# Histogram batches of odd chunks dealt to four groups, a 112 by 112 histogram, and a reordered start and tail in a two-layer graph kernel

**Profiler page.** How to read it: one execution, slowest core, us unless ns; L and a number is a source line. 1 busy time by engine, 2 the same in 40 slices (tenths; PEclk the granted TensorE clock), 3 DMA queues, 4 the chain that set the end, 5 groups by cost and what they waited for, 6 DMA issues and landing times.

```text
span 3601.6 us, 52990 instructions
## 1 busy us (share of the span) xinstructions
PE 3108.2 (86%) x15547; PEld 2704.1 (75%) x15547; DVE 2676.4 (74%) x4913; ACT 1012.7 (28%) x605; POOL 2670.7 (74%) x2833
## 2 busy tenths in 40 slices
PE   5899999999999999994059999999999999999900
PEld 5788888888888888883048888888888888888700
DVE  6888888888888888886457767676767677676733
ACT  2122222222222222220123333333333333333310
POOL 7777777777777777775767777777777777777766
PEclk8999999999999999996579999999999999999955
DMA  4222222222222222222122322323232323232321
GB/s 98 44 67 43 66 43 43 66 43 66 43 43 66 43 66 43 54 52 61 36 63 61 102 61 75 87 71 91 61 101 61 101 60 101 61 81 63 68 63 39
DMA packets 128256, 230.12 MB, mean 64 GB/s; under 512 B 62713, under 2 KB 109108, under 8 KB 118501
## 3 DMA queue, kind: packets, MB, share of 16 engines
q0 software_dynamic: 90112, 69.39, 13.6%
q1 hardware_dynamic: 37798, 158.65, 12.2%
q10 hardware_dynamic: 190, 0.59, 0.1%
HBM read 139.31 MB, written 89.11 MB: 63 GB/s over the span
## 4 chain that ended last, share of the span: by engine, by line
PE 19%; DVE 17%; issue 8%; POOL 5%; ACT 3%; DMA 1%; DVEq 0%; ACTq 0%; POOLq 0%
PE ps_c L851 19%; DVE scan L1098 8%; POOL rows_sb L772 5%; DVE rows_sb L1125 3%; DVE rows_sb L1145 3%; ACT node_wide L606 2%; DVE ps_t L1120 1%; DVE gath L1187 1%; ACT ps_t L637 0%; ACT ps_hist L637 0%; POOL gath L701 0%; DVE mask L1134 0%; DVE gath L1151 0%; DMA rows_sb<-scan_rows,end_sb 0%; DVE spread L1330 0%
## 5 line engine op out<-in xcount | busy, mean ns | idle before, releaser
L851 PE MATMUL ps_c<-table,node_wide 128*128 128x480 f32 (+1 forms) x13680 | 2981.2, 378 | 205.0 <-issue 145.8
L851 PEld LDWEIGHTS ps_c<-table,node_wide 128*128 128x128 f32 x13680 | 2561.6, 190 | 579.4 <-issue 151.6
L701 POOL DMA_INDIRECT gath<-c_rows,idx x1292 | 1224.8, 948 | 416.6 <-issue 392.2
L701 POOL DMA_INDIRECT gath<-x_rows,idx x1292 | 1219.8, 944 | 411.6 <-issue 392.9
L606 ACT ACTIVATE node_wide<-rows_sb 128x2560 fp32r<-128x2560 bf16 (+1 forms) x348 | 803.2, 2309 | 2192.9 <-DVE rows_sb L1125 2192.9
L1145 DVE TENSOR_TENSOR rows_sb<-ps_c,mask 128x960 f32<-128x960 f32 (+1 forms) x348 | 394.6, 1134 | 630.8 <-PE ps_c L851 615.1
L1098 DVE TENSOR_TENSOR_SCAN scan<-ps_t,scan,gath 128x64 f32<-128x64 f32 (+1 forms) x2496 | 610.1, 325 | 3.1 <-ACT gath L641 1.8
L1125 DVE TENSOR_TENSOR rows_sb<-ps_t,threshold 128x2560 bf16<-128x2560 int16 (+1 forms) x348 | 510.9, 1468 | 12.1
L1151 DVE TENSOR_REDUCE gath<-rows_sb 128x96 f32<-128x960 f32 (+1 forms) x348 | 395.3, 1136 | 12.0
L1052 DVE TENSOR_TENSOR hot_both<-ps_t,dst_lo 128x1024 bf16<-128x1024 f32 x208 | 251.7, 1210 | 3.5 <-PE ps_hist L838 3.5
L772 POOL DMA_INDIRECT rows_sb<-scan_rows,end_sb x196 | 185.0, 944 | 62.0 <-issue 59.1
(11 more groups left out here) (125 smaller groups left out, 417.4 us busy)
## 6 DMA issues: line engine op xcount, KB each, us to landing
scan_rows<-scan SPq DMA_DIRECT2D x50, 1536.0 KB
spread<-edge_attr SPq DMA_DIRECT2D x24, 1536.0 KB
gath<-c_rows SPq DMA_DIRECT2D x1408, 0.2 KB
gath<-x_rows SPq DMA_DIRECT2D x1408, 0.2 KB
gath<-c_rows,idx POOLq DMA_INDIRECT x1292
gath<-x_rows,idx POOLq DMA_INDIRECT x1292
srcs<-src_key SPq DMA_DIRECT2D x37, 448.0 KB, 4.3
srcs<-src_key SPq DMA_DIRECT2D x12, 416.0 KB, 4.3
```

The source lines that it names most:

```text
L701: pool.indirect_dma_start(gath[:, slot, t * D:(t + 1) * D], None, table, bass.IndirectOffsetOnAxis(ap=idx[:, slot, t:t + 1], axis=0),).the ...
L851: mm = pe.matmul(made if R_OF[j] < R else acc[ring][:, g, :], node_wide[:, ring, j, g, :], table[:, part, j * W_ROW:j * W_ROW + R_OF[j] * ...
```

**Starting point.**

- median of 3 runs: 3600.82 us (3598.87 to 3604.04)
- profiled execution, its own time: 3603.35 us
- profiled execution, span: 3601.6 us
- PE busy: 3108.2 us (86%)
- DVE busy: 2676.4 us (74%)
- POOL busy: 2670.7 us (74%)
- ACT busy: 1012.7 us (28%)
- PE matmul of the picks (L851), 13,680: 2981.2 us
- PE matmul of the histogram (L838), 1,661: 124.0 us
- DVE one-hots of the histogram (L1052, L1055), 208 each: 251.7 and 199.8 us
- POOL gathers of each layer (L701), 1,292: 1224.8 and 1219.8 us

**Computes.**

```python
def layer0(h, theta_w, theta_b, phi_w, phi_b, src, dst):
    phi_all = h @ phi_w.T + phi_b
    diff = h[dst] - h[src]
    e = diff @ theta_w.T + theta_b + phi_all[src]
    out = segment_max(e, dst, num_segments=12500)
    return where(isneginf(out), 0.0, out)

def layer1(node_feat, edge_feat, src, dst, eps):
    m = relu(node_feat[src] + edge_feat)
    return (1.0 + eps[0]) * node_feat + segment_sum(m, dst, num_segments=12500)

x = layernorm(x + layer0(x, ...))
x = layernorm(x + layer1(x, edge_attr_48, src, dst, eps))
```

**Change tried.** The histogram is 112 by 112 instead of 98 by 128. In the first layer an odd chunk's batches are dealt as 2, 2, 2, 2 behind four groups instead of 1, 2, 2, 1, 2 behind five; the first two chunks' and the tail's batches are dealt anew. The first tail chunk of the first layer picks 14 steps on TensorE instead of 8. The last chunk (8 steps) lies at steps 40 to 47 of slot 1, beside the 37-step chunk, with its indices and edges loaded together with that chunk's, and its gathers wait only for the ones before them and not for the scan of the 37-step chunk. At the start the bias loads come ahead of the key loads, and VectorE works the dense products before the chain that makes the keys.

```diff
+    TAIL_OFF = [0, 0, 0, 40]
-    HI = NP // P
+    LOW = 112
+    HI = NP // LOW
-    BATCHES_OF = [(), (0,), (1, 2), (3, 4), (5,), (6, 7), ()]
-    FIRST_BATCHES_OF = [(2, 3, 4), (5, 6), (7, 8, 9), (10, 11), (12, 13), (14, 15), ()]
-    TAIL_BATCHES_OF = [[(), (0, 1), (2, 3), (4, 5, 6, 7)], [(), (8, 9), (10, 11), (12, 13)]]
-    LAST_BATCHES = (14, 15)
+    BATCHES_OF = [[(), (0,), (1, 2), (3, 4), (5,), (6, 7), ()], [(), (0, 1), (2, 3), (4, 5), (6, 7), (), ()]]
+    FIRST_BATCHES_OF = [(2, 3, 4), (5, 6, 7), (8, 9, 10), (11, 12, 13), (14, 15), (), ()]
+    TAIL_BATCHES_OF = [[(), (0, 1), (2, 3), (4,), (5, 6), (7, 8), ()], [(), (9, 10), (11, 12), (13, 14)]]
+    LAST_BATCHES = (15,)
-    TAIL_PICKED = [[8, 8], [PICKED, 8]]
+    TAIL_PICKED = [[PICKED, 8], [PICKED, 8]]
...
+            sp.dma_start(bias[:, 0, :], phi_b.partition_broadcast(P)).then_inc(bias_loaded, 16)
+            sp.dma_start(bias[:, 1, :], theta_b.partition_broadcast(P)).then_inc(bias_loaded, 16)
             for h in range(2):
                 rows = KEY_ROWS * h
                 sp.dma_start(key_src[rows:rows + MAIN + 1, :].bitcast(i32),
...
-            sp.dma_start(bias[:, 0, :], phi_b.partition_broadcast(P)).then_inc(small_loaded, 16)
-            sp.dma_start(bias[:, 1, :], theta_b.partition_broadcast(P)).then_inc(small_loaded, 16)
...
                 load_idx(0, pair, slot, t0, n)
+                if tail_number(pair, slot) == 1:
+                    load_idx(0, *tail_chunks[3])
...
-                pool.wait_ge(idx_loaded[slot], rounds(layer, pair) * 16)
-                if not first:
+                j = tail_number(pair, slot)
+                pool.wait_ge(idx_loaded[slot], rounds(layer, pair) * 16 + (16 if j == 1 else 0))
+                if not first and j != 3:
                     pool.wait_ge(scanned, at(layer, pair, slot) - 1)
...
                 for t in range(n):
-                    mm = pe.matmul(ps_hist[0:HI, 0:P], hot_hi[:, slot, t, :], hot_lo[:, slot, t, :],
+                    mm = pe.matmul(ps_hist[0:HI, 0:LOW], hot_hi[:, slot, t, :], hot_lo[:, slot, t, :],
                                    start=False, stop=last and t == n - 1, skip_group_check=True)
...
-                        for b in BATCHES_OF[i - 1]:
+                        for b in BATCHES_OF[slot][i - 1]:
                             count_batch(pair * (2 * BATCHES) + (slot * BATCHES + b), b % 2, B)
...
+            (keep_products, table_rest and their loop now stand here, ahead of the key chain)
             dve.wait_ge(at_src_loaded, 16)
             dve.tensor_scalar(at_made, at_src, float(ROW_BYTES), None, ALU.mult).then_inc(starts_made, 1)
             (key chain: seven operations of 52 x 896)
-            (keep_products, table_rest and their loop stood here, behind the key chain)
...
-            dve.tensor_scalar(scratch_i, dst_sb[:, :], 7, None, ALU.logical_shift_right).then_inc(prep, 1)
+            dve.tensor_scalar(scratch, dst_sb[:, :], 1.0 / LOW, -(LOW - 1) / (2.0 * LOW), ALU.mult, ALU.add)\
+               .then_inc(prep, 1)
             dve.wait_ge(prep, 6)
-            dve.tensor_copy(dst_hi[:, :], scratch_i).then_inc(prep, 1)
+            dve.tensor_scalar(scratch, scratch, ROUND, None, ALU.add).then_inc(prep, 1)
             dve.wait_ge(prep, 7)
-            dve.tensor_scalar(scratch_i, dst_sb[:, :], 127, None, ALU.bitwise_and).then_inc(prep, 1)
+            dve.tensor_scalar(dst_hi[:, :], scratch, ROUND, None, ALU.subtract).then_inc(prep, 1)
             dve.wait_ge(prep, 8)
-            dve.tensor_copy(dst_lo[:, :], scratch_i).then_inc(prep, 1)
+            dve.scalar_tensor_tensor(out=dst_lo[:, :], in0=dst_hi[:, :], scalar=-float(LOW), in1=dst_sb[:, :],
+                                     op0=ALU.mult, op1=ALU.add).then_inc(prep, 1)
```

More of the change, by code:

```diff
@@ L22, in gnn_resnorm @@
     FROM_X = 32
+    TAIL_OFF = [0, 0, 0, 40]
+    assert TAIL[1] <= TAIL_OFF[3] and TAIL_OFF[3] + TAIL[3] <= T
     assert 0 < TAIL[1] <= T and LAST > MAIN * T and CHUNKS % 2 == 0
@@ L26, in gnn_resnorm @@
     NLAST = N - (P - 1) * K
-    HI = NP // P
+    LOW = 112
+    HI = NP // LOW
+    assert HI * LOW == NP and HI <= P
     B = 8
     BATCHES = T // B
-    BATCHES_OF = [(), (0,), (1, 2), (3, 4), (5,), (6, 7), ()]
-    FIRST_BATCHES_OF = [(2, 3, 4), (5, 6), (7, 8, 9), (10, 11), (12, 13), (14, 15), ()]
-    TAIL_BATCHES_OF = [[(), (0, 1), (2, 3), (4, 5, 6, 7)], [(), (8, 9), (10, 11), (12, 13)]]
-    LAST_BATCHES = (14, 15)
+    BATCHES_OF = [[(), (0,), (1, 2), (3, 4), (5,), (6, 7), ()], [(), (0, 1), (2, 3), (4, 5), (6, 7), (), ()]]
+    FIRST_BATCHES_OF = [(2, 3, 4), (5, 6, 7), (8, 9, 10), (11, 12, 13), (14, 15), (), ()]
+    TAIL_BATCHES_OF = [[(), (0, 1), (2, 3), (4,), (5, 6), (7, 8), ()], [(), (9, 10), (11, 12), (13, 14)]]
+    LAST_BATCHES = (15,)
     TAIL_STEPS = sum(TAIL)
@@ L88, in gnn_resnorm @@
     scan_dram = nc.dram_tensor("scan_rows", [P * STEPS, D], fp32).ap()
-    end_dram = nc.dram_tensor("last_edge", [HI, P], i32).ap()
-    has_dram = nc.dram_tensor("has_edges", [HI, P], fp32).ap()
+    end_dram = nc.dram_tensor("last_edge", [HI, LOW], i32).ap()
+    has_dram = nc.dram_tensor("has_edges", [HI, LOW], fp32).ap()
     c_tiles = c_dram.rearrange("(p k) d -> p k d", k=K)
@@ L153, in gnn_resnorm @@
         dst_lo = sb("dst_lo", [P, STEPS], bf16)
-        hot_both = sb("hot_both", [P, 2 * B * (HI + P) // 2], fp32)
-        hot_lo = hot_both[:, 0:B * P].bitcast(bf16).rearrange("p (s b l) -> p s b l", s=2, b=B)
-        hot_hi = hot_both[:, B * P:B * (P + HI)].bitcast(bf16).rearrange("p (s b l) -> p s b l", s=2, b=B)
+        hot_both = sb("hot_both", [P, 2 * B * (HI + LOW) // 2], fp32)
+        hot_lo = hot_both[:, 0:B * LOW].bitcast(bf16).rearrange("p (s b l) -> p s b l", s=2, b=B)
+        hot_hi = hot_both[:, B * LOW:B * (LOW + HI)].bitcast(bf16).rearrange("p (s b l) -> p s b l", s=2, b=B)
         scratch = hot_both[:, 0:STEPS]
-        scratch_i = scratch.bitcast(i32)
         q_p = hot_both[:, 0:KEY_ROWS * PICKED]
@@ L189, in gnn_resnorm @@
         fix = sb("fix", [P, D], fp32)
-        count, has_h = (diag[0:HI, h, :] for h in range(2))
-        total, end_f = (hot_both[0:HI, h * P:(h + 1) * P] for h in range(2))
-        end_i = lane_i[0:HI, :]
+        count, has_h = (diag[0:HI, h, 0:LOW] for h in range(2))
+        total, end_f = (hot_both[0:HI, h * P:h * P + LOW] for h in range(2))
+        end_i = lane_i[0:HI, 0:LOW]
         row_at = sb("row_at", [1, P], i32)
@@ L221, in gnn_resnorm @@
         dst_loaded = sem("dst_loaded")
+        bias_loaded = sem("bias_loaded")
         small_loaded = sem("small_loaded")
@@ L244, in gnn_resnorm @@
         gathered = [sem(f"gathered{s}") for s in range(2)]
+        last_gathered = sem("last_gathered")
         edge_loaded = [sem(f"edge_loaded{s}") for s in range(2)]
@@ L311, in rows_done @@
         def rows_done(layer, pair, slot):
-            rows_of = [[n - m for n, m in zip(TAIL, TAIL_PICKED[of] + [0, 0])] for of in range(2)]
+            rows_of = [[n - m for n, m in zip(TAIL, TAIL_PICKED[of] + [0, TAIL[3]])] for of in range(2)]
             all_tail = sum(rows_of[0][slot::2])
@@ L360, in picked_from, with chunk_off @@
             return TAIL[1] - TAIL_PICKED[layer][1] if tail_number(pair, slot) == 1 else T - PICKED_OF[layer][slot]
+        def chunk_off(pair, slot):
+            j = tail_number(pair, slot)
+            return 0 if j is None else TAIL_OFF[j]
         PIECES = T * D // BANK
@@ L392, in load_idx @@
             def load_idx(layer, pair, slot, t0, n):
-                sp.dma_start(idx[:, slot, 0:n], src[:, bass.ds(t0, n)]).then_inc(idx_loaded[slot], 16)
+                off = chunk_off(pair, slot)
+                sp.dma_start(idx[:, slot, off:off + n], src[:, bass.ds(t0, n)]).then_inc(idx_loaded[slot], 16)
             load_idx(0, 0, 0, 0, T)
@@ L422, in _, with store @@
             load_idx(0, 0, 1, T, T)
-            def store(slot, t0, n):
-                sp.dma_start(scan_tiles[:, bass.ds(t0 * D, n * D)], scan[:, slot, 0:n * D])\
+            def store(slot, t0, n, off=0):
+                sp.dma_start(scan_tiles[:, bass.ds(t0 * D, n * D)], scan[:, slot, off * D:(off + n) * D])\
                   .then_inc(scan_stored[slot], 16)
@@ L434, in store_last @@
                     sp.wait_ge(scanned, at(layer, pair, slot) + 1)
-                    store(slot, t0, n)
+                    store(slot, t0, n, TAIL_OFF[j])
             def load_srcs(layer, pair, slot):
@@ L502, in _ @@
             sp.dma_start(has_sb[:, :], has_tiles).then_inc(ends_back, 16)
[L504 to L507, removed]
+            sp.wait_ge(scanned, at(0, *tail_chunks[3][:2]) - 1)
+            store(1, *chunks_end[3])
             store_last(0)
@@ L533, in _, with load_tail_edges @@
                         bring_rows(1)
-            for pair, slot, t0, n in tail_chunks:
+            def load_tail_edges(pair, slot, t0, n):
+                off = chunk_off(pair, slot) * D
+                for part in (FULL_LOW, FULL_HIGH):
```

(84 more changed lines are left out.)

23 lines of the change are left out of this document (1 added, 22 removed).

**Estimate beforehand.** The TensorE and VectorE chain was taken to set the time of the eleven looped pairs, GpSimd's gathers running slightly faster. Gains: loop 32, tail -15 + 8.5, second layer 1, start nothing: 26 us, so 3576 us, range 3556 to 3602.

**Effect.** About level: a run takes 0.43% less time than it did.

The changed kernel takes 3586.38 us (median of 5 runs, 3585.77 to 3587.29) against 3601.09 us before on the same chip: the ratio is 0.9957, with a 95% interval of 0.9945 to 0.997. It is 14.7 us faster; 3576 us was forecast, with a range of 3556 to 3602.

What follows compares the result with a forecast made beforehand.

Steps and rivals of the forecast that it cites:

- both new waits: First layer's loop, odd chunk: second batch after the third group 1.5 us late, next chunk's widening 1.6 us late; 3.1 us.
- a lone wait of 1.75 us: Kernel before: an isolated TensorE wait followed by 40 matmuls in 8.74 us, full speed; so no slow stretch was expected.
- The way in which the kernel would have become slower: Loop: both new waits pull the clock down, 2.4 us each, while the tail's groups stay; about 3615 us, slower 0.10.
- the loop would give 32 us: First layer's eleven looped pairs: net gain of 2.9 us per pair, 32 us over eleven.
- The part for the waits and the clock: Loop, per pair: about 5.2 us lost to two close waits and slow matmuls behind them, against 3.1 us of new waits.
- the narrower histogram: Loop: twelve per cent fewer columns in 128 histogram matmuls, an estimated 0.8 us per pair.
- the start would come out even: Kernel's start: about 4 us from filling a wait, offset by three batches behind one group and slower index arithmetic; nothing net.
- VectorE's wait for a load: Kernel's start: a 9.0 us wait, to be partly filled by the reordering, about 4 us.
- would cost 15 us for three more groups: First layer's tail: six more picked steps, 26 us on TensorE less about 11 us, so 15 us later.
- get 8.5 back for the late gathers: First layer's end: the last chunk's 8.52 us wait for its gathers goes.
- the 11 us taken off for hidden work: First layer's tail: waits, slow clock and batches now hidden, about 11 us off the added groups' 26 us.
- the second layer would give 1 us: Second layer's tail: a gain of 1 us.

**Why the prediction was right in direction and range, and 10 us too hopeful.**

The changed kernel took 3586.4 us, 14.7 us less than before; 3576 was forecast, and the terms of the forecast add up to 26.5 us of gain, which is 3575. The main cause of the gain is TensorE's clock in the first layer's loop. Before, TensorE stopped twice within 3.5 us, for the two histogram batches behind the half-size group that ends each odd chunk, and then ran its next matmuls partly at the lower of its two levels; afterwards it stops as long, but in two places at least 33 us apart, and the clock stays up. With the new dealing of the odd chunks' batches alone the kernel took 3585.8 us against 3602.2, the waits of a pair stayed at 2.8 us, and the pair fell from 127.9 to 125.8 us, which is 23.8 us over eleven pairs; the matmuls that ran slow in them before account for 24.5. With all of the change but this dealing the kernel took 3605.7 us: the rest, from which the forecast took 3.3 us of gain, costs 3.5.

The Trainium skill ("TensorE: Matmul & The Clock Gate", the section "A second HAM failure mode: psum-queue depth-cycling") says that in another kernel frequent short idles between groups of matmuls made the clock swing between its two levels, so that throughput fell although the median matmul was that of the full level. The loop agrees as to the swing: 27.14 to 28.18 us for 120 matmuls behind two close waits, 25.75 behind a single one.

- That both new waits would come, 1.5 and 1.6 us long, and would not pull the clock down: right in the loop. They are 1.38 and 1.65 us, and none of the groups behind them was slow. But the reason given, that 40 matmuls had run at full speed behind a lone wait of 1.75 us, was one case: behind a lone wait of 1.77 us in the first chunks of the changed kernel 40 matmuls took 10.31 us instead of 8.74, so the step was in part lucky. The way in which the kernel would have become slower, a fall of the clock at each wait of the loop, did not happen; by its own terms it leads to about 3627 us and not to the 3615 that was said (1.9 us lost in each of eleven pairs, and the 5.5 us of the tail and the second layer).
- That the loop would give 32 us: the direction was right, the term too large; it gave 26.6. The part for the waits and the clock was well sized: 5.2 us lost before less 3.1 us of new waits is 2.1 us a pair, 23 us in all, and the new dealing alone gave 24 in the loop. Two errors cancelled in it: the 28.15 us for 120 matmuls was one of the six longer cases of eleven (the other five took about 27.2), and the slow second batch, about 0.4 us a pair, was left out. What was mis-sized is the narrower histogram, put at 0.8 us a pair; with the wide one put back alone a pair took 0.33 us more. An eighth of the time for which these matmuls hold TensorE would be 0.86 us a pair, but sixteen of them fell only from about 0.86 us to 0.80, which is 0.5 us a pair. A batch that ends just ahead of a wait for VectorE cannot shorten the pair, since VectorE still needs 2.0 us for one batch (896 and 896 elements instead of 1,024 and 784); that this takes up the rest is argued and not separated.
- That the start would come out even: this step failed, by 5.5 us, as much as the loop. I reckoned 4 us won by filling VectorE's wait for a load, and as much lost in the first chunks. Nothing was won, because VectorE waits 8.15 us for the biases instead and later 2.65 us for the row starts, so the first one-hot comes 0.3 us later. And 5.5 us were lost, all of it by the new dealing of the first two chunks' batches, which puts three behind each of four groups in a row: with these dealt as before and all else changed, the kernel took 3580.7 us instead of 3586.4, and TensorE was as early as before.
- That the tail (the shorter chunks that end the first layer) would cost 15 us for three more groups and get 8.5 back for the late gathers: right in size, though the 11 us taken off for hidden work stood on no row. From TensorE's first pick matmuls behind the loop to the scan of the 37-step chunk it takes 112.3 us (1547.66 to 1659.96) instead of 99.1 (1568.73 to 1667.86), 13.2 us more, and from there to the node stage's first gather 26.0 us instead of 34.9: a net loss of 4.3 us instead of 6.5. With eight picked steps in the tail's first chunk instead of fourteen, the kernel took 3581.6 us. What I had not seen is what the added picks are good for once the loop is faster: with the new dealing alone the scan of the tail's first chunk waited 10.3 us for its gathers. Fourteen picks are more than that asks.
- That the second layer would give 1 us: the stretch from the node stage on was 0.5 us shorter in the profiled pair, which is too little to tell from chance.

In the profiled executions the misses of the start (5.5 us), the loop (5.4) and the second layer (0.5), less 2.2 us by which the tail did better, make the 9.2 us between 26.5 forecast and 17.3.

That the clock was the cause was shown by parting the waits, which left their sum as it was. What exactly brings it down was not settled: in the kernel before, joining the two waits into one of 3.4 us left the fall in eight of eleven pairs and gave 3598.7 us, and in the tail of the run with the new dealing alone two close waits of 1.75 and 1.36 us left 40 matmuls at 8.74 us.

**What to carry to other kernels.**

Where TensorE is nearly full, look at what the matmuls behind a wait cost, and not only at the wait: compare the same group behind a wait and elsewhere. Two waits that cannot be removed may be parted, which here gave 24 of the 27 us that the loop gained; but look afterwards at every place, as a lone wait was not always harmless. Put no more filler work behind one group than there are buffers: with two buffers, three batches behind each of four groups in a row cost 5.5 us here. When the loop becomes faster, see next which engine that was never waited for runs without a gap (here the gathers, with an estimated 126.0 us a pair beside 125.5), and change the balance by no more than that engine needs.

**What the runs showed of the hardware.**

- In the loop of the kernel before, TensorE's clock fell after all eleven pairs of waits of 1.42 to 1.44 and 1.36 us with one batch of 0.65 us between them. It fell after none of the waits of 1.34 to 1.73 us that stood alone in the loops of the changed kernel and of the four variants with the new dealing. After single waits of 3.43 to 3.46 us it fell in eight of eleven pairs, with nothing in the rows before them that tells the pairs apart.
- Outside the loop neither holds every time. Of three lone waits of 1.77 us in the first chunks of the changed kernel one was followed by 40 matmuls in 10.31 us (granted clock 0.50 for 2 us) and two by 40 in 8.74 or 8.75. Two close waits of 1.75 and 1.36 us in the tail were followed by 40 matmuls in 10.32 us in the kernel before, and in 8.74 us with the new dealing alone.
- The Trainium skill ("TensorE: Matmul & The Clock Gate", the section "What's actually happening") says that the clock gate lets through either all of the clock or half of it. The profile's 0.62 and 0.69 are means of stretches of 5 us; the matmuls that were slow throughout agree with a half. Eight histogram matmuls took 1.09 us at the low clock and 0.65 at the full one, sixteen 1.95 and 1.09: eight more cost 0.86 us and 0.44.
- Sixteen histogram matmuls of 128 columns held TensorE for 0.86 us and sixteen of 112 columns for 0.80 us, while their weights grew from 98 to 112 columns. The time followed the columns that stream, though by 7% for an eighth of them; both sizes changed at once, so their shares were not parted.
